# A delta-rule attention block with a mixture of experts on eight cores: all pieces of work of the four quarters in a new order

## The chip, the cores and the metric

One Trainium2 chip, all eight cores, each with its own 2 of the 16 sequences and no traffic between them. The metric is the device time of the slowest core in microseconds (us). A core has five engines, each with its own queue that runs in order: TensorE (PE in the rows; its weight loads are PEld), VectorE (DVE), ScalarE (ACT), GpSimd (POOL) and SyncE (SP), which here issues all DMAs. They wait for each other through semaphores.

## The reference

Input x is 16 x 512 x 128. It is a transformer block: x + attention(layernorm(x)), then x + experts(layernorm(x)).

```python
k = short_conv(x @ Wk.T + bk, conv_k)          # q, v in the same way; 4 taps; v goes through silu
k = k / (norm(k) + 1e-6)                       # per head of 8 channels, q too
b = sigmoid(x @ Wbeta.T + bbeta)[..., None] * k
def step(carry, xs):                           # chunks of the sequence, with the state W_t, W_avg
    T = tril(Bi @ KiT, k=-1)
    Ui = inv(eye + T) @ (Vi - Bi @ W_t)
    W_new = W_t + KiT @ Ui
    W_avg_new = coef1 * W_avg + coef2 * W_t + KiT @ (Ui * w_i)
    O_i = Qi @ W_avg * a + Qi @ W_t * c + T_mat * (Qi @ KiT) @ Ui
o = rms_norm(O) * rms_w;  x = x + o @ Wout.T + bout
# experts: softmax over 8 logits, the 2 best kept, silu(gate) * up, down; and a shared expert of width 352 behind a sigmoid
```

## The kernel before

A core's 512 tokens of 2 sequences are worked in four quarters of 128 tokens a sequence. Each quarter has three stages: the preparation, the recurrence with the state, and the experts. The stages of different quarters overlap: while the recurrence of quarter c runs, the experts of quarter c - 1 and the preparation of quarter c + 1 run beside it.

**Preparation.** Layer norm (`ln1`, `xn1`: VectorE, the root on ScalarE), then thirteen pieces `prep` that share one PSUM bank, `ps_prep`: the transposed input (L583, split into two halves by L831 on ScalarE and L1089 on VectorE), four projections k, q, v, beta (L561 to L563, three passes each; ScalarE writes them with L842 and L844 or, for beta, the tanh of L849), norms (L591, root L853), two scales (L596, applied by VectorE in L1128), four `gram` pieces (L604, copied to `G` by L860) and the keys (L599, L903). VectorE convolves (`conv`, `convv`, three L1097 each), ScalarE squares (L872). `inverse` (L1115, L1116) makes reciprocal norms on VectorE and ScalarE widens them (L883). GpSimd makes `mix` (L1348, L1349), `values` (L1357) and fifteen `cross` pieces (L1371), whose sums over a head the gram pieces make.

**Solve.** Thirty VectorE instructions a quarter put the triangular inverse into X: for each of 15 steps a multiply (`tmp`, L1148) and an add (`X`, L1150), of 480 columns at first and 32 at last. Both operands of both lie in SBUF. The first waits for all cross pieces and for the values.

**Recurrence.** Eight links a quarter in two halves j. A link is `u` (L628, L634 on TensorE, `Uh` by L913 on ScalarE) and `w` (L643 on TensorE, `Wm` by L1168 on VectorE, from PSUM). The first `u` waits for the solve. Beside it: `usum` on GpSimd (UF, UZ: L1406, L1408), `Z`, scores `S` (L617; ST L1162 on VectorE), `blocks` (KX L894 on ScalarE, QX L1379 on GpSimd), `stage` (QZ L1392 on GpSimd), `rep` and `spread`, outputs `O` (L678, L920), root-mean-square norm, `oT` (L708) and `xout` (L715, added to x by VectorE L1213), `ln2` and `xn2` (the root is L866 again, the normalisation L1059).

**Experts.** `ffn` has 39 pieces a quarter: x2T (L736, L950, L1267), the logits, fifteen pairs of gate and up (L561 to L563; silu on ScalarE L969, product on VectorE L1271), six down pieces (L756, L760, L764) whose results ScalarE weights (L964). GpSimd sums them (L479 to L483), in the last quarter VectorE. `route` on VectorE picks the two best.

**Two more kinds.** `split` 0 and 1 split the weights into a rounded high part and the rest. Part 1 is that of the experts: ScalarE rounds 3850 columns to `w_high` (L821) and GpSimd subtracts them to `w_low` (L1418); both read SBUF only. A `warm` piece is work for TensorE with no use of its own:

```python
def keep_warm():
    for _ in range(2):
        pe.matmul(ps_f[0][:, 0:P], ident, ident, start=True, stop=True)
```

The result is read by no one. `ident` is a part of `c_all`, for whose DMA TensorE waits before anything else (`pe.wait_ge(const_in, 16)`).

**What sets the order.** A table, `PLACES`, gives each piece one place from 0 to 627. Every engine goes through the same list and issues its own share of each piece, so the place decides before what a piece stands on each of its engines, and waits between engines are added where data or buffers need them:

```python
def order():
    items = []
    for kind, places in PLACES.items():
        ...
        items += zip(places, instances)
    return [item for _, item in sorted(items)]
```

Of the kernel before, what the change touches and what calls it, by code (L numbers as in the profile page):

```python
# [164 lines left out]
def per(items, who):  # L165
# [16 lines left out]
    conv=(11, 25, 87, 103, 174, 189, 333, 340),
    values=(13, 100, 310, 397),
    cross=(14, 15, 16, 17, 19, 20, 21, 22, 23, 28, 29, 32, 46, 47, 52, 88, 90, 91, 138, 140, 141, 147, 167, 179,
    180, 195, 196, 209, 210, 211, 265, 266, 274, 279, 281, 282, 284, 286, 287, 288, 289, 304, 306, 311, 331, 348,
    349, 350, 372, 373, 387, 388, 391, 392, 393, 394, 395, 403, 404, 405),
    convv=(27, 105, 227, 386),
    inverse=(34, 111, 205, 363),
    solve=(40, 41, 43, 44, 45, 51, 54, 55, 56, 58, 59, 62, 63, 70, 72, 73, 74, 77, 80, 81, 82, 84, 85, 92, 93, 94,
# [1317 lines left out]
```

## Time and profile before

| | before |
|---|---|
| median of 3 runs | 266.05 us (265.82 to 266.94) |
| span of the profiled execution, slowest core | 264.9 us (all cores 259.5 to 264.9) |
| TensorE busy | 209.4 us, 79% |
| VectorE busy | 180.8 us, 68% |
| ScalarE busy | 143.7 us, 54% |
| GpSimd busy | 89.7 us, 34% |

The profiled execution has no time of its own beside its span; the median of the runs is 1.15 us above the span, which is what lies around it (start and end of the program). The chain that ended last is 52% TensorE and 25% VectorE, and goes back and forth between them, so no one engine's busy time is the bound.

### The profile page before, as it was taken

What the parts mean: (1) busy time and instruction counts of PE and PEld (TensorE: products, weight loads), DVE (VectorE), ACT (ScalarE), POOL (GpSimd) and SP (SyncE); (2) the same over time, 40 slices, a digit from 0 to 9 for tenths busy, and PEclk for the clock granted to TensorE, in tenths of its full rate; (3) what the DMA queues carried; (4) which work ended last, traced back from release to release, by engine and by line L of the source; (5) the groups of instructions that cost most, each with busy time, mean ns of one, the idle gap of its engine ahead of it and who ended that gap; (6) DMA issues with size and microseconds to landing.
All of it is one profiled execution on the core that took longest, in us unless ns stands there. A gap on an engine that the chain in (4) does not pass through costs nothing.

```text
span 264.9 us, 6555 instructions; the slowest of 8 cores (259.5 to 264.9 us)
## 1 busy us (share of the span) xinstructions
PE 209.4 (79%) x2448; PEld 166.4 (63%) x2448; DVE 180.8 (68%) x461; ACT 143.7 (54%) x360; POOL 89.7 (34%) x146
## 2 busy tenths in 40 slices
PE   0667643429897685999999899999889999759892
PEld 0546212427554562776998658879658899649882
DVE  4455199996579988778898895799776452346422
ACT  2377248125544475755788586458656427455352
POOL 4002914900579002840403486260570010630000
PEclk9999795755999568699999999999999999968997
DMA  6992000000000000011200002020000000000000
GB/s 104 316 319 101 0 0 2 0 0 0 4 4 2 0 2 0 2 27 28 50 5 0 2 13 60 4 52 0 2 24 0 2 4 4 0 20 2 1 0 20
DMA packets 6719, 7.79 MB, mean 29 GB/s; under 512 B 2592, under 2 KB 5792, under 8 KB 6432
## 3 DMA queue, kind: packets, MB, share of 16 engines
q1 hardware_dynamic: 6688, 7.38, 10.0%
q8 instruction: 19, 0.31, 0.5%
q14 instruction: 12, 0.10, 0.1%
HBM read 6.07 MB, written 1.31 MB: 28 GB/s over the span
## 4 chain that ended last, share of the span: by engine, by line
PE 52%; DVE 25%; ACT 9%; issue 8%; DMA 2%; POOL 2%; SPq 0%; ACTq 0%; DVEq 0%; POOLq 0%
DVE tmp L1148 9%; PE ps_f L561 7%; DVE X L1150 7%; PE ps_f L562 5%; PE ps_f L563 5%; PE ps_prep L604 4%; PE ps_a L634 4%; DVE cv L1097 3%; PE ps_f L760 2%; DMA c_all<-in_consts 2%; PE ps_w L643 2%; PE ps_f L756 2%; PE ps_b L617 2%; PE ps_f L771 2%; POOL G L1371 2%
## 5 line engine op out<-in xcount | busy, mean ns | idle before, releaser
L1148 DVE TENSOR_TENSOR tmp<-G,X 128x480 f32<-128x480 f32 (+14 forms) x60 | 38.7, 645 | 7.3 <-POOL G L1371 5.7
L561 PE MATMUL ps_f<-x2T_high,w_low 128*128 128x256 f32 (+1 forms) x106 | 36.5, 345 | 1.0 <-issue 1.0
L1271 DVE TENSOR_TENSOR hid<-silu,ps_f 128x256 f32<-128x256 f32 x51 | 21.3, 418 | 17.0 <-PE ps_f L563 8.8
L1150 DVE TENSOR_TENSOR X<-X,tmp 128x480 f32<-128x480 f32 (+14 forms) x60 | 30.1, 502 | 1.2
L562 PE MATMUL ps_f<-x2T_low,w_high 128*128 128x256 f32 (+1 forms) x106 | 31.0, 292 | 0.0
L563 PE MATMUL ps_f<-x2T_high,w_high 128*128 128x256 f32 (+1 forms) x106 | 30.8, 290 | 0.0
L969 ACT ACTIVATE silu<-ps_f 128x256 f32<-128x256 f32 x51 | 19.5, 384 | 19.8 <-PE ps_f L563 19.2
L561 PE MATMUL ps_prep<-xT_high,w_low 128*128 128x256 f32 x16 | 8.3, 516 | 20.6 <-ACT pre L844 14.5
L1371 POOL TENSOR_TENSOR G<-X,K 128x240 f32<-128x240 f32 (+14 forms) x60 | 24.3, 441 | 0.3
L964 ACT ACTIVATE wsum<-ps_f,mixw 128x128 f32<-128x128 f32 x63 | 17.9, 371 | 11.5 <-PE ps_f L760 11.0
L561 PEld LDWEIGHTS ps_f<-x2T_high,w_low 128*128 128x128 f32 (+1 forms) x106 | 20.3, 192 | 5.9 <-issue 4.6
L1097 DVE SCALAR_TENSOR_TENSOR cv<-pre,w_all,cv 128x256 f32<-128x256 f32 x36 | 18.4, 514 | 4.4 <-ACT pre L844 3.5
L562 PEld LDWEIGHTS ps_f<-x2T_low,w_high 128*128 128x128 f32 (+1 forms) x106 | 20.5, 194 | 1.1 <-issue 1.1
L1348 POOL TENSOR_SCALAR beta<-beta 128x256 f32<-128x256 f32 x4 | 1.6, 405 | 57.6 <-DVE K L1128 57.6
L479 POOL TENSOR_TENSOR wsum<-wsum 128x512 f32<-128x512 f32 x6 | 7.9, 1308 | 39.0 <-ACT wsum L964 39.0
L771 PE MATMUL ps_f<-c_all 128*128 128x128 f32 x96 | 20.9, 383 | 0.0
L604 PE MATMUL ps_prep<-G,c_all 128*128 128x480 f32 x32 | 18.0, 648 | 3.5 <-POOL G L1371 2.0
L563 PEld LDWEIGHTS ps_f<-x2T_high,w_high 128*128 128x128 f32 (+1 forms) x106 | 20.6, 194 | 0.2
L771 PEld LDWEIGHTS ps_f<-c_all 128*128 128x128 f32 x96 | 19.2, 289 | 1.7 <-issue 1.5
L561 PEld LDWEIGHTS ps_prep<-xT_high,w_low 128*128 128x128 f32 x16 | 4.3, 268 | 23.2 <-ACT pre L844 16.3
L860 ACT COPY G<-ps_prep 128x480 f32<-128x480 f32 x16 | 9.0, 560 | 15.5 <-PE ps_prep L604 15.5
L913 ACT ACTIVATE Uh<-ps_a,c_all 64x128 f32<-64x128 f32 x32 | 11.5, 361 | 10.4 <-PE ps_a L634 9.5
(192 smaller groups left out, 506.3 us busy)
## 6 DMA issues: line engine op xcount, KB each, us to landing
whole<-in_split SPq DMA_DIRECT2D x1, 1925.0 KB, 12.1
w_all<-in_weights SPq DMA_DIRECT2D x1, 1216.0 KB, 16.6
UX<-u_rows SPq DMA_DIRECT2D x16, 64.0 KB, 2.0
c_all<-in_consts SPq DMA_DIRECT2D x1, 516.0 KB, 12.9
u_rows<-KTb SPq DMA_DIRECT2D x2, 256.0 KB, 15.8
out_y<-x SPq DMA_DIRECT2D x4, 128.0 KB, 1.7
xin<-in_x SPq DMA_DIRECT2D x1, 384.0 KB, 14.8
c_all<-in_consts SPq DMA_DIRECT2D x1, 339.0 KB, 6.4
```

The lines of the kernel that those rows point to most:

```text
L561: pe.matmul(o, lhs[1], rhs[0], start=True, stop=False)
L562: pe.matmul(o, lhs[0], rhs[1], start=False, stop=False)
L563: return pe.matmul(o, lhs[0], rhs[0], start=False, stop=True)
L604: mm = pe.matmul(ps_prep[:, 0:GCOLS], blockones, G[:, v, r * GCOLS:(r + 1) * GCOLS], start=True, stop=True)
L771: pe.matmul(ps_f[0][:, 0:P], ident, ident, start=True, stop=True)
L964: ins = act.activation(wsum[:, j % 2, e, :], bank[:, (e % 4) * D:(e % 4 + 1) * D], ACT.Copy, scale=mixw[:, j, e:e + 1])
L969: act.activation(silu[:, k % 2, :], bank[:, 0:FREE], ACT.Silu).then_inc(ffn_act, 1)
L1097: ins = dve.scalar_tensor_tensor(out=cv[:, u, x_], in0=pre[:, u, x_, :, j:j + TOK], scalar=convw[:, x_, j:j + 1], in1=cv[:, u, x_], op0=AL ...
L1148: solve_chain.step(dve.tensor_tensor(tmp[:, :, :, 0:m], over(Ts, 1, 2), over(Xu[:, :, :, s], 3, m), ALU.mult))
L1150: ins = dve.tensor_tensor(Xu[:, :, :, s + 1:], Xu[:, :, :, s + 1:], tmp[:, :, :, 0:m], ALU.add)
L1271: dve.tensor_tensor(hid[:, k, :], silu[:, k % 2, :], bank[:, 0:FREE], ALU.mult).then_inc(ffn_dve, 1)
L1371: pool.tensor_tensor(G[:, u, OFF[s]:OFF[s] + NCH * m].rearrange("p (c t) -> p c t", c=NCH), Bc[:, :, s + 1:], over(Kc[:, :, s], 2, m), ALU ...
```

## The change

Only the numbers in `PLACES` change: the same pieces with the same instructions stand at other places, on every engine. Two lines of the table show its form:

```diff
-    split=(2, 69),
+    split=(16, 92),
-    warm=(5, 7, 8, 24, 30, 31, 33, 48, 49, 50, 61, 78, 79, 99, 104, 109, 110, 113, 114, 162, 190, 213, 214, 215),
+    warm=(0, 9, 11, 12, 14, 15, 17, 19, 22, 23, 30, 33, 56, 57, 58, 91, 93, 95, 109, 132, 197, 213, 214, 215),
```

What that does is seen in the order of the instructions. The first is the beginning of TensorE's queue. `ps_f<-c_all` is a warm piece (two instructions of identity by identity), `ps_prep<-c_all,xn` the transposition of quarter 0's input. Before:

```order
L554 UNCONDITIONAL_BRANCH
L583 MATMUL ps_prep<-c_all,xn 128x128 x2
L771 MATMUL ps_f<-c_all 128x128 x2
L561 MATMUL ps_prep<-xT_high,w_low 128x256
L562 MATMUL ps_prep<-xT_low,w_high 128x256
L563 MATMUL ps_prep<-xT_high,w_high 128x256
L771 MATMUL ps_f<-c_all 128x128 x4
```

And now:

```order
L554 UNCONDITIONAL_BRANCH
L771 MATMUL ps_f<-c_all 128x128 x16
L583 MATMUL ps_prep<-c_all,xn 128x128 x2
L561 MATMUL ps_prep<-xT_high,w_low 128x256
L562 MATMUL ps_prep<-xT_low,w_high 128x256
L563 MATMUL ps_prep<-xT_high,w_high 128x256
L771 MATMUL ps_f<-c_all 128x128 x4
```

Eight warm pieces (16 instructions) moved ahead of the first transposition.

The second place is ScalarE's queue around the rounding of the experts' weights, `w_high<-whole 128x3850`. `xT_high` is the transposed input of quarter 1, `cv` and `pre` its projections, `Uh` the first links of quarter 0's recurrence. Before:

```order
L860 COPY G<-ps_prep 128x480 x4
L903 COPY KTb<-ps_prep 32x2x128 x4
L831 ACTIVATE xT_high<-ps_prep 128x4x2x32
L821 CAST w_high<-whole 128x3850
L894 COPY KX<-K 32x4x32 x4
L842 ACTIVATE cv<-ps_prep,tap_bias,w_all 128x256
L844 ACTIVATE pre<-ps_prep,w_all 128x2x128
L842 ACTIVATE cv<-ps_prep,tap_bias,w_all 128x256
```

And now:

```order
L844 ACTIVATE pre<-ps_prep,w_all 128x2x128
L872 ACTIVATE sq<-cv 128x256 x2
L849 ACTIVATE beta<-ps_prep,half_bbeta 128x256
L853 ACT_TABLE_LOAD
L853 ACTIVATE norm<-ps_prep 128x128
L821 CAST w_high<-whole 128x3850
L913 ACTIVATE Uh<-ps_a,c_all 64x128
L883 ACTIVATE sq<-norm,c_all 128x2x64 x4
```

The rounding went from before quarter 1's projections to behind its norms, right ahead of quarter 0's first `Uh`. On GpSimd the subtraction that follows it now stands behind both QX and both QZ of quarter 0:

```order
L1371 TENSOR_TENSOR G<-X,K 128x16
L1357 TENSOR_TENSOR X<-cv,beta 128x256
L1392 TENSOR_TENSOR QZ<-Q,c_all 128x128
L1379 TENSOR_TENSOR QX<-Q,c_all 128x512 x2
L1392 TENSOR_TENSOR QZ<-Q,c_all 128x128
L1418 TENSOR_TENSOR w_low<-whole,w_high 128x3850
```

Before, the values (`X<-cv,beta`) stood ahead of the cross pieces (`G<-X,K`), and one QX and one QZ ahead of `w_low`. On VectorE the end of quarter 0's solve is now followed by these, of which the norm arithmetic works from SBUF to SBUF and `Wm` from PSUM:

```order
L1148 TENSOR_TENSOR tmp<-G,X 128x32
L1150 TENSOR_TENSOR X<-X,tmp 128x32
L1115 TENSOR_SCALAR norm<-norm 128x128
L1116 RECIPROCAL norm<-norm 128x128
L1168 TENSOR_TENSOR Wm<-ps_w,c_all 128x256
```

Before, two convolutions and `Wm` stood between the solve and the norm arithmetic; now those convolutions stand within the solve, between its steps 4 and 5.

The third place is near the end of ScalarE's queue: `rstd<-rstd,eps` is the root of the last quarter's second layer norm, `wsum` the weighted sums of quarter 2's experts, `oT` the last quarter's outputs. Now it reads:

```order
L964 ACTIVATE wsum<-ps_f,mixw 128x128 x9
L935 COPY oT<-ps_b 128x256
L964 ACTIVATE wsum<-ps_f,mixw 128x128 x4
L866 ACTIVATE rstd<-rstd,eps 128x2
L964 ACTIVATE wsum<-ps_f,mixw 128x128 x5
L950 CAST x2T_high<-ps_f 128x256
```

Before, all nine sums behind `oT` stood ahead of the root; five of them moved behind it.

## Rows read from the trace of the kernel before

**Rows 1.** Windows: length, busy PE, PEld, DVE, ACT, POOL (instructions), PE clock, DMA, GB/s.
```profile
33.00:58.00 25.00, 8.39 (x30) 5.78 (x30) 24.03 (x33) 10.81 (x20) 11.05 (x4) 0.69 0.00 1
125.00:150.00 25.00, 24.71 (x338) 21.42 (x336) 21.87 (x58) 19.15 (x57) 6.43 (x10) 1.00 0.07 14
```

**Rows 2.** Timeline, TensorE at the start: start, duration, engine, line, what, count, idle before.
```profile
8.87 0.69 PE L583 MATMUL ps_prep<-c_all,xn 128*128 128x128 f32 x2 [8.87 <-DMA c_all<-in_consts]
...
11.43 1.91 PE L771 MATMUL ps_f<-c_all 128*128 128x128 f32 x8
...
25.08 1.50 PE L771 MATMUL ps_f<-c_all 128*128 128x128 f32 x12
```

**Rows 3.** Timeline at the first instructions of quarter 0's solve.
```profile
32.56 1.26 POOL L1379 TENSOR_TENSOR QX<-Q,c_all 128x512 f32<-128x512 f32 x1
32.64 2.07 DVE L1148 TENSOR_TENSOR tmp<-G,X 128x480 f32<-128x480 f32 x1 [5.72 <-POOL G L1371]
...
33.78 0.41 POOL L1392 TENSOR_TENSOR QZ<-Q,c_all 128x128 f32<-128x128 f32 x1
```

**Rows 4.** Timeline where the experts' weights are split.
```profile
39.67 3.41 ACT L821 CAST w_high<-whole 128x3850 fp32r<-128x3850 f32 x1
...
43.16 8.48 POOL L1418 TENSOR_TENSOR w_low<-whole,w_high 128x3850 fp32r<-128x3850 f32 x1 [8.96 <-ACT w_high L821]
43.48 8.40 DVE L1148 TENSOR_TENSOR tmp<-G,X 128x224 f32<-128x224 f32 x1
```

**Rows 5.** Timeline: quarter 0's q convolution and two projections in a row.
```profile
14.98 1.53 DVE L1097 SCALAR_TENSOR_TENSOR cv<-pre,w_all,cv 128x256 f32<-128x256 f32 x3 [0.82 <-ACT pre L844]
15.00 0.58 PE L561 MATMUL ps_prep<-xT_high,w_low 128*128 128x256 f32 x1 [1.02 <-ACT pre L844]
...
17.03 0.58 PE L561 MATMUL ps_prep<-xT_high,w_low 128*128 128x256 f32 x1 [1.02 <-ACT pre L844]
```

**Rows 6.** Timeline of quarter 1's beta and norms.
```profile
57.85 0.58 PE L561 MATMUL ps_prep<-xT_high,w_low 128*128 128x256 f32 x1 [8.44 <-ACT pre L844]
...
58.90 0.47 ACT L849 ACTIVATE beta<-ps_prep,half_bbeta 128x256 f32<-128x256 f32 x1 [1.10 <-PE ps_prep L563]
...
60.25 1.28 ACT L853 ACT_TABLE_LOAD   x1
...
61.54 0.28 ACT L853 ACTIVATE norm<-ps_prep 128x128 f32<-128x128 f32 x1
```

**Rows 7.** Timeline of VectorE: solve, the multiply of step 5, the add of step 14.
```profile
40.31 0.49 DVE L1148 TENSOR_TENSOR tmp<-G,X 128x320 f32<-128x320 f32 x1
...
58.13 0.22 DVE L1150 TENSOR_TENSOR X<-X,tmp 128x32 f32<-128x32 f32 x1
```

**Rows 8.** Timeline: cross pieces, quarter 0's recurrence and two links, quarter 1's solve and recurrence.
```profile
26.80 5.81 POOL L1371 TENSOR_TENSOR G<-X,K 128x240 f32<-128x240 f32 x15
...
58.66 0.41 PE L628 MATMUL ps_a<-c_all,X 128*128 128x128 f32 x1
...
67.18 0.36 ACT L913 ACTIVATE Uh<-ps_a,c_all 64x128 f32<-64x128 f32 x1 [2.80 <-PE ps_a L634]
...
69.38 0.36 ACT L913 ACTIVATE Uh<-ps_a,c_all 64x128 f32<-64x128 f32 x1 [1.51 <-PE ps_a L634]
...
77.55 0.72 DVE L1148 TENSOR_TENSOR tmp<-G,X 128x480 f32<-128x480 f32 x1
...
101.58 0.33 PE L628 MATMUL ps_a<-c_all,X 128*128 128x128 f32 x1 [1.90 <-DVE X L1150]
```

**Rows 9.** Timeline at the last quarter's second layer norm.
```profile
229.07 0.93 PE L764 MATMUL ps_f<-w_all,hid 128*128 128x128 f32 x6
...
230.80 0.17 DVE L1221 RECIPROCAL rstd<-rstd 128x2 f32<-128x2 f32 x1 [2.06 <-ACT rstd L866]
231.00 1.80 DVE L1059 TENSOR_SCALAR x2n<-x,mv,rstd 128x128 f32<-128x128 f32 x2
...
232.95 0.41 PE L736 MATMUL ps_f<-c_all,x2n 128*128 128x128 f32 x2 [2.94 <-DVE x2n L1059]
```

More of the change, by code:

```diff
@@ L182 @@
[L182 to L189, printed above, removed]
[5 rows of a table removed]
@@ L215 @@
-    store=(219, 498, 504, 592),
-    ffn=(225, 229, 231, 235, 237, 238, 244, 246, 247, 252, 253, 254, 259, 262, 264, 268, 276, 277, 291, 292, 295,
[7 rows of a table removed]
-    route=(233, 400, 522, 590),
-    bias=(236, 240, 448, 542),
+    ln1=(3, 43, 48, 50),
+    xn1=(10, 46, 145, 255),
+    split=(16, 92),
+    mix=(4, 94, 198, 400),
+    prep=(20, 21, 24, 26, 41, 42, 49, 51, 62, 66, 67, 68, 69, 70, 71, 72, 73, 87, 88, 120, 124, 149, 160, 162, 163,
+    164, 175, 176, 177, 178, 193, 207, 229, 233, 248, 276, 281, 287, 291, 297, 307, 318, 322, 333, 371, 381, 384,
@@ new lines @@
+    429, 445, 463, 470, 480),
+    warm=(0, 9, 11, 12, 14, 15, 17, 19, 22, 23, 30, 33, 56, 57, 58, 91, 93, 95, 109, 132, 197, 213, 214, 215),
+    carry=(13, 63, 83, 296),
+    conv=(25, 28, 78, 79, 191, 194, 347, 348),
+    values=(44, 136, 328, 449),
+    cross=(5, 6, 7, 8, 18, 27, 31, 32, 34, 35, 36, 37, 38, 39, 40, 113, 114, 115, 122, 123, 125, 126, 134, 135, 138,
+    146, 157, 158, 169, 174, 208, 211, 212, 236, 237, 260, 261, 263, 265, 266, 267, 268, 270, 271, 272, 408, 409,
+    411, 412, 416, 417, 418, 419, 424, 425, 426, 428, 447, 450, 452),
@@ new lines @@
+    convv=(29, 131, 241, 379),
+    inverse=(45, 112, 222, 375),
+    solve=(53, 54, 60, 61, 64, 65, 74, 75, 76, 77, 80, 81, 84, 85, 86, 89, 90, 97, 98, 99, 100, 101, 102, 103, 104,
[5 rows of a table added]
+    silu=(55, 137, 273, 404),
+    blocks=(52, 59, 206, 302, 353, 354, 430, 531),
+    stage=(47, 82, 262, 343, 362, 396, 554, 555),
+    usum=(96, 181, 210, 329, 394, 456, 457, 566),
+    u=(111, 117, 121, 128, 130, 142, 148, 159, 218, 225, 230, 238, 243, 254, 282, 300, 361, 369, 373, 378, 387, 397,
+    423, 442, 499, 503, 510, 514, 526, 537, 551, 561),
@@ new lines @@
+    w=(116, 119, 127, 129, 139, 144, 150, 202, 224, 227, 234, 240, 247, 259, 292, 317, 366, 372, 376, 383, 391, 410,
+    435, 478, 501, 507, 512, 521, 532, 542, 556),
+    S=(118, 151, 242, 319, 382, 458, 517, 562),
+    Z=(140, 143, 161, 231, 244, 264, 308, 370, 399, 432, 460, 511, 518, 527, 565),
+    rep=(133, 168, 185, 251, 487, 519, 520, 564),
+    spread=(141, 180, 189, 398, 488, 522, 523, 563),
+    O=(147, 179, 283, 330, 433, 471, 552, 571),
+    osquare=(182, 332, 476, 572),
+    osum=(199, 336, 477, 573),
@@ L226 @@
+    onorm=(209, 342, 497, 577),
+    oT=(216, 346, 500, 578),
+    xout=(223, 360, 502, 580),
+    ln2=(226, 363, 504, 581),
+    xn2=(228, 365, 506, 584),
+    store=(434, 625, 626, 627),
+    ffn=(232, 235, 239, 245, 246, 249, 250, 252, 253, 256, 257, 258, 269, 277, 278, 279, 288, 289, 293, 294, 295,
[7 rows of a table added]
+    route=(274, 427, 553, 620),
+    bias=(1, 2, 323, 484),
 )
```

27 lines of the change are left out of this document (removed), and 24 rows, old and new, of tables (ffn, solve).

## The prediction

> **What bounds the kernel now.** I read the windows first, then the timeline of the first 80 us, then the chain of waits and the timeline of the last 40 us. From 125 to 150 us TensorE is busy for 24.71 of 25 us,; from 33 to 58 us it is busy for 8.39 us only, while VectorE is busy for 24.03 us [rows 1]. So the program has a first part (to about 100 us) that is a chain of latencies through the preparation and the triangular solve of quarters 0 and 1, a middle in which TensorE hardly rests, and a last part that is a chain again. A delay in the first part is passed on through the middle nearly whole: TensorE has no rest there that could take it up. The profiled execution has a span of 264.9 us; the median of the runs is 266.05 us, 1.15 us more. I work out changes of the span and add them to the median.
>
> **The start on TensorE (costs).** Before, TensorE's first work after the constants land, at 8.87 us, is the transposition of quarter 0's input, and the rest of the preparation hangs on it link by link [rows 2]. Now eight keep-warm pieces stand ahead of it, each two multiplications of the identity with itself; the trace records four passes for each piece, so 32 passes. They need the same constants, so they can't begin earlier. Eight passes took 1.91 us at 11.43 us, 0.24 us a pass, and twelve took 1.50 us at 25.08 us, 0.125 us a pass [rows 2]. Bounds: 32 x 0.125 = 4.0 us and 32 x 0.24 = 7.7 us. The engine ran at the slow pace at 11 us and at the fast one after its long run of passes around 20 to 25 us, so I take twelve slow and twenty fast: 2.9 + 2.5 = 5.4 us. Two small things go the other way: the transposition comes at a running engine (0.25 us less), and before, eight passes stood between the first two projections and made the second late by 0.36 us. Three small things cost: ScalarE now squares quarter 0's q before the beta tanh (0.4 us), and layer-norm statistics of quarter 1 stand ahead of the reciprocal norms on VectorE and wait for a root on ScalarE (0.5 us). Sum: about 5.6 us, 4 to 8. The solve of quarter 0 starts at 32.64 us before [rows 3], so at 38.2 us now.
>
> **GpSimd beside the solve (costs).** The solve's multiplies and adds read two operands from SBUF. At 32.64 us the first took 2.07 us, while GpSimd made QX (1.26 us) and QZ (0.41 us), though the same multiply of quarter 1 took 0.72 us: VectorE stood until both were done [rows 3, 8]. Now GpSimd does QZ, QX, QX, QZ in a row after the values, 3.3 us. I take 3.4 us of standing, 2.0 us more than now; the lower bound is one QX, 1.3 us, if VectorE gets in between. The Trainium skill ("SBUF — State Buffer", the section Who interferes with whom) says that whoever starts first holds the pair for that one instruction, so that VectorE could get in after the first; that would take up to 2 us off the cost. The rows show it standing through two. The second QX, which came later in the solve before, is then out of the way.
>
> **w_low, the long piece of GpSimd (moved).** Before, ScalarE rounds the experts' weights at 39.67 us (3.41 us), GpSimd starts the subtraction at 43.16 us and runs 8.48 us, and the solve's multiply that meets it takes 8.40 us [rows 4], where its neighbours in size take 0.49 us or less [rows 7]. So 8.0 us of the first part is this stall. Now the rounding stands on ScalarE behind the norms of quarter 1. Is VectorE out of the solve by then? Both sides hang on quarter 1's projections, which I time from quarter 0's: from one projection's matmul to the next 2.03 us, and VectorE starts the q convolution together with the next projection, both as soon as ScalarE has written q [rows 5]. Let v be the end of ScalarE's write of the values' projection.
> ScalarE: two squares of 0.42 us to v + 0.84; the beta matmul starts at v and its tanh 1.05 us later, 0.47 us long, to v + 1.57; table load 1.28 us; root 0.28 us, to v + 3.17; rounding 3.41 us; w_low starts at v + 6.7 [rows 4, 6]. No table load is in front of this tanh, since the silu before it left the right one, as at 58.90 us [rows 6].
> VectorE: q convolution from v - 2.0 to v - 0.57; then steps 5 to 14 of the solve, 20 instructions, from 0.49 us down to 0.22 us, mean 0.355 us and 0.02 us apart, 7.5 us, and a small copy, 0.1 us [rows 7]. The last add would start at v + 6.8, and quarter 1's norm arithmetic, two operations from SBUF to SBUF, at v + 7.0.
> So w_low comes 0.1 to 0.3 us too early: the last add, or else the norm arithmetic that stands ahead of Wm, meets it and stands 8.4 us. The stall of before isn't hidden; it stands at the last link instead of the middle one. It is a race with a margin less than half a microsecond, and the slowest of eight cores counts.
> The Trainium skill ("ScalarE: Activation LUTs", what ACT_TABLE_LOAD costs) adds a drain of about 1.38 us to each switch; with it w_low would start at v + 8.1, after the solve, and the race would be won. Here the root starts 1.29 us after the table load does, with no such drain to be seen [rows 6].
>
> **Where the first part ends.** The solve starts at 38.2 us; standing, first multiply and the rest to quarter 1's transposed input take 3.4 + 0.65 + 0.65 + 1.28 + 1.22 + 0.43 = 7.6 us, to 45.8 us; three projections of 2.03 us bring v to 51.9 us; w_low runs from 58.6 to 67.1 us. The state recurrence of quarter 0 starts at 67.4 us where it started at 58.66 us: +8.7 us. Part comes back. Before, 20 warm passes stand among the first links; now nearly none. A link takes 2.2 us (Uh at 67.18, then 69.38 us), so Uh of the fourth is at about 67.9 + 3 x 2.2 + 1.6 for the scores and scales put between = 76.1 us. GpSimd then makes the sums (1.0 us), all fifteen cross pieces (5.81 us) and the values (0.72 us): quarter 1's solve starts at 84 us, before 77.55 us: +6.5 us [rows 8]. From there to quarter 1's recurrence it was 24.0 us; GpSimd's QX, QX and two bias adds are gone from beside it, worth some 2 us, so 22 us: 106 us for 101.58 us, +4.4 us.
>
> **The middle.** TensorE's pieces are the same, so the time is the same where it never rests. What changes is where it must wait for the solves. In the last quarter one expert piece (16 passes, 2 x 1.16 us), the transposition and projection of the output (0.4 + 0.71 us) now stand behind the quarter's first link instead of ahead of it, where the solve is what TensorE waits for: +2 us, with bounds from -3 to +4 us for all the middle. Routing now comes after the up pieces; ScalarE needs its result only at the first down piece, and 2.0 us of it lies beside TensorE's 2.2 us there.
>
> **The tail (gains).** At the last layer norm VectorE waits 2.06 us for a root that ScalarE makes in 0.3 us, because it stands behind five weighted sums, and the normalisation then takes 1.80 us, with GpSimd's sums beside it; TensorE has its last piece at 229.07 + 0.93 us and starts again at 232.95 us [rows 9]. Now the root stands ahead of those five sums: 1.7 us earlier, and the normalisation is through before GpSimd begins, which I put at 1.2 us more: TensorE's pause of 2.9 us goes, -2.9 us. All after it is one chain to the end.
>
> Sum: 4.4 + 2 - 2.9 = +3.5 us, so 269.5 us.
>
> **The rivals.** (a) The race is won (so too if a table load kept ScalarE longer than the row shows): w_low starts after the norm arithmetic, at v + 7.1 or later, and its 8.5 us lie beside operations with an operand in PSUM, which GpSimd does not hold up. For: the margin is small. Against: the sum above, and that each of eight cores must win it. Then the recurrence starts at 59 us, quarter 1's solve at 78.3 us (bound by w_low's end at 67.1, mix 1.2, sums, cross pieces and the scores), its recurrence at 99.5 us, -2 us; with the middle's +1 and the tail's -2.9: 262.5 us, faster. (b) Race lost, but the middle takes the delay up: TensorE's 99% busy holds waits inside it (it waits there for the solves twice), and the new order hides them, -3 us for the middle in place of +2: 264.5 us. (c) The warm passes stay slow (7.7 us) and the middle loses too (+4): 4.4 + 2.3 + 4 - 2.9, 274 us. (d) It does nothing: the late parts absorb all, 266 us.
>
> **How the numbers follow.** My forecast 0.48, (a) 0.2, (b) 0.12, (c) 0.1, (d) 0.1. The forecast's own range is 267 to 272 us. To leave out no more than 2 in 10 the range must take in (a): 262 to 273.5 us. What a measurement here tells from no change is 0.5%, 1.3 us. Faster: (a) 0.17, (b) 0.09 and a little of the rest, 0.3. Same: 0.14. Slower: 0.56.
>
> **What will show it.** The first transposition at 13 to 16.5 us and not at 8.9; the first solve multiply over 2 us long at about 38 us; one add or norm operation of VectorE of about 8.5 us beside w_low, near 59 us; quarter 1's solve starting near 84 us; TensorE's pause before the last x2T under 1 us. The forecast is wrong if w_low meets no operation from SBUF (then a), or if the time from quarter 1's recurrence to the last x2T, 131.4 us before, changes by more than 4 us.

## The result and the profile after

The changed kernel takes 267.92 us where the kernel before, run beside it, takes 266.01 us (medians). The ratio is 1.009 (95% interval 1.006 to 1.013): slower by about 0.9%. The forecast was 269.5 us, its own range 267 to 272 us. The profiled execution of the changed kernel took 267.5 us, its span 265.7 us on core 5. In one of the eight executions of the changed kernel, and further down in two of six of e2, two of eight of e10 and one of six of e11, a group of cores ran slower: the medians count these executions (without them they would be 267.7, 261.1, 260.8 and 256.7 us), the ratios do not.

How the eight cores stand comes first. The view lists span and mean granted clock of each core; before:

```profile
...
core 7: 264.9 us, clock 0.896
die 0 (median of its cores): 260.8 us, clock 0.906
die 1 (median of its cores): 260.9 us, clock 0.901
```

and after:

```profile
...
core 5: 265.7 us, clock 0.880
...
die 0 (median of its cores): 264.6 us, clock 0.887
die 1 (median of its cores): 265.1 us, clock 0.885
```

The medians of the dies are 4 us apart, the slowest cores 0.8 us. The time is that of the slowest core, and core 7 of before, from which all rows ahead of the prediction come, was 4 us behind its neighbours. That execution is not quite the usual one. Over the eleven executions of before that ran beside e1 to e4 the median core takes 261.8 us and the slowest 264.5 us, and over seven of the changed kernel 264.0 and 265.9 us: 2.1 and 1.4 us apart. So each step below is read on the slowest cores (7 before, 5 after) and, as "median", over all eight.

Windows of the changed kernel, which answer to [rows 1] (length, busy PE, PEld, DVE, ACT, POOL, TensorE's clock, DMA, GB/s):

```profile
33.00:58.00 25.00, 15.07 (x52) 7.89 (x52) 16.43 (x30) 13.75 (x29) 7.97 (x17) 0.57 0.00 0
125.00:150.00 25.00, 24.80 (x328) 20.53 (x327) 22.49 (x64) 17.84 (x48) 7.77 (x12) 1.00 0.09 21
```

TensorE is as busy in the window from 125 to 150 us as before. In the first part VectorE is busy for 16.4 of 25 us where it was for 24.0, since its long standing has left this window, and TensorE's granted clock is 0.57 instead of 0.69. Timeline of TensorE at the start (start, duration, engine, line, what, count, idle before and its releaser), for [rows 2]:

```profile
8.72 6.48 PE L771 MATMUL ps_f<-c_all 128*128 128x128 f32 x32 [8.72 <-DMA c_all<-in_consts]
...
15.04 0.38 PE L583 MATMUL ps_prep<-c_all,xn 128*128 128x128 f32 x2
```

32 keep-warm passes of 0.20 us stand between the constants and the first transposition. GpSimd and VectorE at the first instructions of quarter 0's solve, for [rows 3]:

```profile
37.74 0.41 POOL L1392 TENSOR_TENSOR QZ<-Q,c_all 128x128 f32<-128x128 f32 x1
37.87 3.60 DVE L1148 TENSOR_TENSOR tmp<-G,X 128x480 f32<-128x480 f32 x1 [5.70 <-POOL X L1357]
38.11 2.49 POOL L1379 TENSOR_TENSOR QX<-Q,c_all 128x512 f32<-128x512 f32 x2
40.55 0.42 POOL L1392 TENSOR_TENSOR QZ<-Q,c_all 128x128 f32<-128x128 f32 x1
```

The multiply begins 0.13 us behind the first QZ and ends when the fourth instruction of GpSimd has ended, 3.60 us long on all eight cores. Where w_low meets VectorE, for [rows 4]:

```profile
60.30 8.37 POOL L1418 TENSOR_TENSOR w_low<-whole,w_high 128x3850 fp32r<-128x3850 f32 x1 [19.34 <-ACT w_high L821]
60.55 8.19 DVE L1150 TENSOR_TENSOR X<-X,tmp 128x32 f32<-128x32 f32 x1
...
68.80 0.47 PE L628 MATMUL ps_a<-c_all,X 128*128 128x128 f32 x1 [9.49 <-DVE X L1150]
```

An add of 0.22 us stands 8.19 us, and TensorE idles 9.49 us for it ahead of quarter 0's recurrence. On five cores it is this last add, on the other three the multiply ahead of it (8.35 us). Between the solve's start and that point stands this row of VectorE:

```profile
47.26 0.42 DVE L1089 TENSOR_TENSOR xT_low<-ps_prep,xT_high 128x256 fp32r<-128x256 f32 x1 [2.51 <-ACT xT_high L831]
```

The solve stands still for 2.51 us, because quarter 1's transposed input is not there yet. On TensorE it comes behind the Gram passes and the keys, and two pairs of Gram passes take 1.97 us each at a granted clock of 0.59, where they took 1.07 us before, at 0.93. Then quarter 1's solve and recurrence, for [rows 8]:

```profile
77.66 0.36 ACT L913 ACTIVATE Uh<-ps_a,c_all 64x128 f32<-64x128 f32 x1 [1.58 <-PE ps_a L634]
...
78.98 4.79 POOL L1371 TENSOR_TENSOR G<-X,K 128x240 f32<-128x240 f32 x9
...
84.42 1.62 POOL L1371 TENSOR_TENSOR G<-X,K 128x96 f32<-128x96 f32 x6
...
87.08 0.42 DVE L1168 TENSOR_TENSOR Wm<-ps_w,c_all 128x256 f32<-128x256 f32 x1 [1.63 <-PE ps_w L643]
...
88.14 0.69 DVE L1162 TENSOR_TENSOR ST<-ps_b,c_all 128x512 f32<-128x512 f32 x1 [0.63 <-PE ps_b L617]
...
88.75 0.65 DVE L1148 TENSOR_TENSOR tmp<-G,X 128x480 f32<-128x480 f32 x1
...
110.69 0.33 PE L628 MATMUL ps_a<-c_all,X 128*128 128x128 f32 x1 [0.46 <-DVE X L1150]
```

The cross pieces are through at 86.0 us, but the first multiply begins at 88.75 us: ahead of it in VectorE's order stand the Wm of the third link of quarter 0's second half, and ST. Between the last cross piece and the multiply lie 1.2 us on four cores and 2.4 to 2.7 us on the other four. The last layer norm, for [rows 9]:

```profile
234.30 0.29 ACT L866 ACTIVATE rstd<-rstd,eps 128x2 f32<-128x2 f32 x1 [1.07 <-DVE rstd L1054]
234.59 0.94 PE L764 MATMUL ps_f<-w_all,hid 128*128 128x128 f32 x6
...
234.83 0.60 DVE L1059 TENSOR_SCALAR x2n<-x,mv,rstd 128x128 f32<-128x128 f32 x2
...
235.57 0.41 PE L736 MATMUL ps_f<-c_all,x2n 128*128 128x128 f32 x2
```

The root comes 0.03 us behind the variance, the normalisation takes 0.60 us instead of 1.80, and TensorE goes on without a pause. What follows also runs at another clock. Eight microseconds from there, before:

```profile
233.00:241.00 8.00, 6.49 (x31) 5.74 (x32) 3.58 (x19) 4.80 (x10) 1.12 (x3) 0.57 0.05 16
```

and after:

```profile
235.60:243.60 8.00, 6.15 (x46) 5.36 (x47) 3.06 (x9) 6.18 (x14) 3.33 (x5) 1.00 0.05 16
```

31 matmul rows at a granted 0.57 (between the 1.2 and the 2.4 GHz level) against 46 at full clock.

The stretches in one table; "median" is the median over the eight cores after less that before, for the last three of each core's own length of the stretch:

| stretch | slowest core before, after | difference | median difference | forecast |
|---|---|---|---|---|
| quarter 0's solve starts | 32.64, 37.87 | +5.2 | +4.8 | +5.6 |
| quarter 0's recurrence starts | 58.66, 68.80 | +10.1 | +9.9 | +8.7 |
| quarter 1's solve starts | 77.55, 88.75 | +11.2 | +11.7 | +6.5 |
| quarter 1's recurrence starts | 101.58, 110.69 | +9.1 | +8.5 | +4.4 |
| from there to the last down piece | 127.5, 123.9 | -3.6 | -1.5 | +2 |
| that piece to the last x2T | 3.88, 0.98 | -2.9 | -2.9 | -2.9 |
| last x2T to the last down piece of all | 26.1, 24.3 | -1.9 | -1.0 | 0 |

### The profile page after: what moved, and what is told of

Same layout as the page of the kernel before. It is cut to its first block, busy times and chain, and to the rows that moved or that the text cites. A ratio compares the mean times of both kernels' runs of the same rounds, so it can differ in the third digit from the quotient of the medians.

```text
span 265.7 us, 6553 instructions; the slowest of 8 cores (262.4 to 265.7 us)
## 1 busy us (share of the span) xinstructions
PE 209.0 (79%) x2448; PEld 163.4 (61%) x2448; DVE 172.1 (65%) x461; ACT 142.4 (54%) x358; POOL 87.1 (33%) x146
## 3 DMA queue, kind: packets, MB, share of 16 engines
q1 hardware_dynamic: 6688, 7.38, 10.1%
## 4 chain that ended last, share of the span: by engine, by line
PE 55%; DVE 18%; ACT 15%; issue 7%; DMA 2%; POOL 1%; SPq 0%; ACTq 0%; DVEq 0%; POOLq 0%
DVE X L1150 7%; PE ps_f L561 6%; PE ps_prep L604 5%; PE ps_f L563 4%; PE ps_f L562 4%; PE ps_a L634 4%; DVE tmp L1148 4%; PE ps_f L771 3%; PE ps_f L760 3%; PE ps_f L756 3%; PE ps_w L643 2%; DMA c_all<-in_consts 2%; PE ps_b L617 2%; PE ps_prep L596 2%; PE ps_prep L561 2%
## 5 line engine op out<-in xcount | busy, mean ns | idle before, releaser
L561 PE MATMUL ps_f<-x2T_high,w_low 128*128 128x256 f32 (+1 forms) x106 | 35.1, 331 | 1.4 <-ACT wsum L964 1.0
L1150 DVE TENSOR_TENSOR X<-X,tmp 128x480 f32<-128x480 f32 (+14 forms) x60 | 33.9, 565 | 1.6
L1148 DVE TENSOR_TENSOR tmp<-G,X 128x480 f32<-128x480 f32 (+14 forms) x60 | 28.8, 480 | 7.6 <-POOL X L1357 5.7
L771 PE MATMUL ps_f<-c_all 128*128 128x128 f32 x96 | 18.2, 362 | 8.7 <-DMA c_all<-in_consts 8.7
L771 PEld LDWEIGHTS ps_f<-c_all 128*128 128x128 f32 x96 | 17.3, 274 | 9.4 <-DMA c_all<-in_consts 8.7
L604 PE MATMUL ps_prep<-G,c_all 128*128 128x480 f32 x32 | 19.8, 707 | 3.8 <-ACT G L860 3.8
L1406 POOL TENSOR_TENSOR UF<-Uh 128x128 f32<-128x128 f32 x8 | 4.4, 550 | 47.8 <-ACT Uh L913 47.8
L628 PE MATMUL ps_a<-c_all,X 128*128 128x128 f32 x32 | 9.8, 305 | 11.0 <-DVE X L1150 11.0
L1168 DVE TENSOR_TENSOR Wm<-ps_w,c_all 128x256 f32<-128x256 f32 x31 | 13.0, 420 | 7.4 <-PE ps_w L643 7.0
L760 PE MATMUL ps_f<-w_all,hid 64*128 64x128 f32 x112 | 16.2, 284 | 0.0
```

The costliest lines, as they stand in the source:

```text
L561: pe.matmul(o, lhs[1], rhs[0], start=True, stop=False)
L604: mm = pe.matmul(ps_prep[:, 0:GCOLS], blockones, G[:, v, r * GCOLS:(r + 1) * GCOLS], start=True, stop=True)
L760: mm = pe.matmul(bank[:, e * D:(e + 1) * D], hid[r, E + e, cols], wdown[r, E + PAIRS * part + e, :], start=False, stop=e == PAIRS - 1, ski ...
L1148: solve_chain.step(dve.tensor_tensor(tmp[:, :, :, 0:m], over(Ts, 1, 2), over(Xu[:, :, :, s], 3, m), ALU.mult))
L1150: ins = dve.tensor_tensor(Xu[:, :, :, s + 1:], Xu[:, :, :, s + 1:], tmp[:, :, :, 0:m], ALU.add)
```

## The experiments

All times are medians, the ratios are to the kernel before run on the same chip beside them.

| run | what | us | ratio, 95% interval |
|---|---|---|---|
| changed | | 267.9 | 1.009, 1.006 to 1.013 |
| e1 | changed, no keep-warm ahead of the first transposition | 262.9 | 0.989, 0.985 to 0.992 |
| e2 | changed, w_low behind the inverse norms | 262.0 | 0.983, 0.978 to 0.987 |
| e3 | first part of before, rest changed | 263.3 | 0.989, 0.984 to 0.993 |
| e4 | before, last root ahead | 260.7 | 0.980, 0.976 to 0.984 |
| e5 | e4 and w_low behind the inverse norms | 259.0 | 0.974, 0.970 to 0.977 |
| e6 | e1 and e2 together | 257.1 | 0.964, 0.960 to 0.969 |
| e7 | changed, scores behind the solve's start | 268.5 | 1.012, 1.008 to 1.016 |
| e8 | changed, w_low in eight instructions | 261.7 | 0.986, 0.981 to 0.990 |
| e9 | e1 and e8 together | 256.8 | 0.966, 0.962 to 0.971 |
| e10 | e4 and w_low in eight | 261.2 | 0.979, 0.976 to 0.983 |
| e11 | e6, the eight keep-warm pieces left out | 256.9 | 0.964, 0.961 to 0.968 |

**e1: the start.** `pieces` is the list that the order function returns; `behind(a, b)` takes a out and puts it right behind b.

```diff
+    for part in reversed(range(8)):
+        behind((0, ("warm", part)), (0, ("prep", 7)))
```

> The changed order, with its eight leading keep-warm pieces put behind the scaling of quarter 0's q on TensorE; nothing else moves. Theory A (the start is a chain and its delay goes through to the end): the first transposition is back at 8.6 to 9 us from 14.4, quarter 0's solve starts at 32 to 33 us instead of 37.2, quarter 1's recurrence at 103 to 105 instead of 108.2, and the time is 263 to 264 us, 4 to 5 less than the changed kernel's 267.9, and 2 to 3 less than before. Theory B (the middle takes such a delay up, as it took up part of the first part's): the solve starts as early, but the time is 266.5 to 267.5. Theory C (the passes at the start pay for themselves through TensorE's clock): the projections behind them run slower, the solve starts only 2 to 3 us earlier, time 265.5 to 266.5.

Measured: transposition at 8.3 us, solve at 33.8, quarter 1's recurrence at 102.0 (medians), 262.9 us. Theory A: 5.0 us of time. The solve itself starts 3.4 us earlier, its first multiply takes 2.4 to 3.1 us instead of 3.60, and quarter 0's recurrence starts 5.1 us earlier. The solve started 1.4 us later than before's because the eight pieces now stood ahead of the first Gram piece; e11 comes back to that.

**e2: the race.**

```diff
                     pool.wait_ge(w_high_in, 2)
+                    pool.wait_ge(inverse_ready, done(Step(0, 1).at(1)))
```

> The changed order, with one wait more: GpSimd begins w_low only when VectorE has finished the inverse norms of quarter 1 (it starts about 1.5 to 2.5 us later than now). Theory A (the race decides: w_low meets a solve add or multiply and stands VectorE for 8.2 us): no VectorE operation near 60 us is longer than 1 us, quarter 0's recurrence starts at 60 to 62 us instead of 68.4, but quarter 1's cross pieces stand behind w_low, so its solve starts at 80 to 83 us instead of 88.0, and the time is 262 to 264 us, against 267.9. Theory B (the recurrence of quarter 0 is not what the rest hangs on, GpSimd's row of mix, sums and cross pieces is, and w_low ends 2 us later): the recurrence starts early, quarter 1's solve at 87 to 90 us, time 267 to 270.

Timeline of core 7:

```profile
61.04 0.33 PE L628 MATMUL ps_a<-c_all,X 128*128 128x128 f32 x1 [1.06 <-DVE X L1150]
61.16 0.95 DVE L1116 RECIPROCAL norm<-norm 128x128 f32<-128x128 f32 x1
...
62.25 8.34 POOL L1419 TENSOR_TENSOR w_low<-whole,w_high 128x3850 fp32r<-128x3850 f32 x1 [21.93 <-DVE norm L1116]
```

w_low starts about 1.8 us later (61.6 against 59.8, median) and no operation of VectorE stands beside it: recurrence at 60.4 instead of 68.4, quarter 1's solve at 80.4 instead of 88.0, time 262.0 us. Theory A. Of the 8.0 us, 5.9 us reach the end by the medians.

This run also showed something else. On six cores the first multiply stood 3.60 us as in the changed kernel; on cores 0 and 6, with VectorE again 0.13 to 0.14 us behind QZ, the engines took turns. Core 6:

```profile
36.18 0.41 POOL L1392 TENSOR_TENSOR QZ<-Q,c_all 128x128 f32<-128x128 f32 x1
36.32 0.79 DVE L1148 TENSOR_TENSOR tmp<-G,X 128x480 f32<-128x480 f32 x1 [5.72 <-POOL X L1357]
36.55 3.31 POOL L1379 TENSOR_TENSOR QX<-Q,c_all 128x512 f32<-128x512 f32 x2
37.14 1.60 DVE L1150 TENSOR_TENSOR X<-X,tmp 128x480 f32<-128x480 f32 x1
```

The multiply took 0.79 us, and the two QX 3.31 us instead of 2.49. Hence e8 and e10.

**e3: where the middle's time went.**

```diff
+    cut = (1, ("u", 0, 0))
+    first, rest = order(PLACES), order(LATER)      # before's places, the changed ones
+    first = first[:first.index(cut)]
+    return first + [piece for piece in rest if piece not in first]
```

> The order of before up to the first link of quarter 1's recurrence, and behind it what is left in the changed order. Theory A (parts add up: first part +8.5 us by the marks, middle -2, tail -3 to -4): quarter 1's recurrence starts at 100 us (median of cores) as in before, the last transposition for the experts at 223 to 225 us, time 259.5 to 262.5 us. Theory B (the changed middle only seems shorter because it starts late, when the solves it waits for are closer): the changed middle costs as much as before's, only the tail gains: 262.5 to 264. Theory C (the changed middle costs 2 us, as the prediction had it, and the trace's gain is the late start alone): 264.5 to 266.

Measured 263.3 us, the range of theory B; but that hangs on cores 4 and 6, which lost 4 us near the end at a granted clock of 0.89 (last section). Over the six executions the median core takes 256.7 us, 5.1 less than before's. Quarter 1's recurrence starts at 97.8 us (before 99.7), and from there to the last down piece of the third experts' quarter it takes 126.7 us, median of the cores, where before takes 125.6 and the changed kernel 124.2. So the changed middle behind before's first part costs 1.1 us, and behind its own saves 1.5. The pieces that before has not yet done at the seam (two of the sums of U, a QX, and the mixing and first three cross pieces of quarter 2, among others) must then be done in the middle; that this makes the 2.5 us was not tested by itself.

The marks say where the difference lies. From quarter 1's first link to quarter 2's it is 44.9 us here, 42.1 in the changed kernel and 44.2 before (medians); from there to the end of the same down piece both changed orders take 82.8 us, before 82.3. The first of these stretches on core 0, in e3 and then in the changed kernel:

```profile
97.27:141.86 44.59, 41.51 (x530) 32.35 (x530) 35.14 (x102) 29.65 (x79) 17.12 (x29) 0.95 0.08 17
107.50:149.53 42.03, 40.33 (x533) 31.94 (x534) 35.91 (x105) 29.36 (x77) 16.92 (x29) 1.00 0.08 18
```

TensorE has as much to do in both, 529 and 533 matmul rows (a window can take in a row of its neighbour). In e3 it idles 2.7 to 3.1 us there, in the changed kernel 1.5 to 2.0; and it is busy for longer, 41.5 to 42.2 us against 40.3 to 40.5 (41.8 on core 2). In the first 6 us of the stretch its granted clock is 0.50 to 0.81 on the eight cores of e3, and 1.00 in the changed kernel but for core 2 (0.76). So the undone pieces have a rival, the clock, which goes with about half of the difference.

**e4: the last root.**

```diff
+    behind((3, ("ln2", 0)), (3, ("xout", 0)))
```

> The kernel before, with one piece moved: the last layer norm's statistics and root stand ahead of the last two down pieces of the third experts' quarter (so ahead of ScalarE's five weighted sums), as in the changed order. Theory A (that root is what TensorE's pause of 2.9 us hangs on): the pause in front of the last x2T falls below 1 us, the granted clock stays high through the gate pieces behind it, time 2.5 to 4 us less than before: 262 to 263.5. Theory B (only the wait for the root goes, 1.7 us, and the normalisation still stands beside GpSimd's sums): 264 to 264.7. Theory C (the weighted sums are then late and hold back what follows): 265.5 to 266.5.

Timeline of core 6, the slowest, and its window behind it:

```profile
228.31 0.29 ACT L873 ACTIVATE rstd<-rstd,eps 128x2 f32<-128x2 f32 x1 [1.08 <-DVE rstd L1061]
228.60 0.93 PE L771 MATMUL ps_f<-w_all,hid 128*128 128x128 f32 x6
...
229.58 0.41 PE L743 MATMUL ps_f<-c_all,x2n 128*128 128x128 f32 x2
```

```profile
229.60:237.60 8.00, 6.15 (x45) 5.27 (x46) 4.43 (x21) 6.13 (x14) 3.33 (x5) 1.00 0.05 16
```

The pause is 0.05 us instead of 2.94, the clock behind it 1.00 instead of 0.57. The time, 260.7 us, is 5.6 us below before's, more than theory A's 2.5 to 4: by the marks of the median core it is 3.6 us in this stretch (2.9 of pause, 0.7 behind it), and the slowest core of this execution was 2 us behind its fellows, where before's was 4 us. Over all executions the median core gains 4.6 us (261.8 to 257.2) and the slowest core 5.6 (264.5 to 258.9); where the 1 us between 3.6 and 4.6 comes from, the marks do not show. One moved piece is worth more than the whole change cost.

**e5 and e6: do the costs add?** e5 is e4 with the wait of e2, e6 has the edits of e1 and e2.

> The kernel before with two edits: the last root ahead of the last two down pieces (as in e4, 260.7 us) and GpSimd's w_low held until VectorE has made the inverse norms of quarter 1 (as in e2). Theory A (w_low's standing is on the path in before too): no add or multiply of quarter 0's solve stands over 8 us; quarter 0's recurrence starts at 50 us instead of 58.4, w_low runs from about 54.5 to 63, quarter 1's solve starts at 72 to 73.5 us instead of 76.4, and the time is 256.5 to 258 us. Theory B (GpSimd's row binds quarter 1's solve, and w_low now ends 12 us later on that row): quarter 1's solve starts at 76 to 78 us, time 260 to 262.

In e5 nothing of the solve stands 8 us any more and quarter 0's recurrence starts at 49.8 us instead of 58.2 in e4. But quarter 1's solve starts at 74.3 instead of 77.1 and its recurrence at 97.4 instead of 100.5: of 8.4 us, 3.0 are left, 1.8 in the time. That is 1 us short of theory A. The held w_low meets another operation of VectorE, on all eight cores: a copy of two columns for a layer norm, 0.17 us long in e4. Core 0:

```profile
54.37 8.31 POOL L1426 TENSOR_TENSOR w_low<-whole,w_high 128x3850 fp32r<-128x3850 f32 x1 [20.06 <-DVE norm L1123]
...
55.84 6.86 DVE L1061 COPY rstd<-mv 128x2 f32<-128x2 f32 x1
```

It takes 5.6 to 7.1 us, and the Wm of the next link stands behind it. Quarter 1's solve then starts 1.9 us behind the cross pieces (74.3, 72.4), right behind a Wm, where in e4 it started 0.2 us behind them (77.1, 76.9). Theory B's mechanism is there too: w_low ends at 62.5 us (50.3 in e4) on the same GpSimd row as the mixing, sums and cross pieces, which end only 4.5 us earlier for 8.4 us gained at the recurrence. What each of the two takes was not separated.

> The changed order with both edits of e1 (262.9 us) and e2 (262.0 us): no keep-warm pieces ahead of the first transposition, and w_low after quarter 1's inverse norms. The changed kernel was 267.9. Theory A (the two costs stand one after the other on one chain): they add, quarter 0's recurrence starts at 55 to 56 us, quarter 1's at 95 to 96.5, time 256.5 to 258 us. Theory B (beyond the first of them something else binds the end): 260 to 262 us.

They add, to within 1 us: 5.0 + 5.9 = 10.9 expected of the sum, 10.8 measured (4.8 + 6.6 and 10.6 without the slower executions); recurrences at 55.6 and 94.6 us. Theory A.

**e7: quarter 1's solve at 88 instead of 84.**

```diff
+    behind((0, ("S", 1)), (1, ("solve", 1)))
+    pieces.remove((1, ("prep", 8)))
+    pieces.insert(pieces.index((0, ("O", 0))), (1, ("prep", 8)))
```

> The changed order with two moves in the stretch from 80 to 90 us: the second scores of quarter 0 (TensorE's eight passes and VectorE's ST) behind the first multiply and add of quarter 1's solve, and the first Gram piece of quarter 1 ahead of quarter 0's first output on TensorE. Theory A (my forecast of 84 us missed these two: the solve waits for the Gram copy and stands behind ST in VectorE's order): quarter 1's solve starts at 86.0 to 86.6 us, right behind the last cross piece, instead of 88.0 (median of the cores), its recurrence 1 to 2 us earlier than 108.2, time 266 to 267 against 267.9. Theory B (the rest of the solve waits for the later Gram pieces and for TensorE anyway): the solve starts early, its recurrence at 107.5 to 108.5, time 267.5 to 268.5.

Timeline of VectorE on core 5:

```profile
87.62 0.42 DVE L1177 TENSOR_TENSOR Wm<-ps_w,c_all 128x256 f32<-128x256 f32 x1 [2.27 <-PE ps_w L652]
87.96 0.65 DVE L1157 TENSOR_TENSOR tmp<-G,X 128x480 f32<-128x480 f32 x1
```

Both theories had the solve start early, and it doesn't (88.0 us, median): with ST and the Gram copy out of the way the first multiply follows on the Wm of the third link of quarter 0's second half, which stands ahead of it in VectorE's order and hangs on TensorE. Quarter 1's recurrence is at 109.2 us, 1.0 later, and the time 268.5 us is the same as 267.9 within the intervals. My guess at the two pieces did not come out, but the run does not clear ST either. The moved Gram piece takes TensorE 1.07 us ahead of that very link, whose first pass goes from 85.08 us in the changed kernel to 86.08 here (core 5), so one move took ST away and the other made Wm late. A kernel with ST alone moved, or with the solve ahead of that link, was not run.

**e8, e9, e10: w_low in eight instructions.**

```diff
+                    for k in range(8):
+                        cols = slice(a + (b - a) * k // 8, a + (b - a) * (k + 1) // 8)
+                        part = pool.tensor_tensor(w_low[:, cols], whole[:, cols], w_high[:, cols], ALU.subtract)
+                    part.then_inc(experts_split, 1)
```

> The changed order, with w_low made in eight GpSimd instructions over an eighth of the columns each, in a row, instead of one. Theory A (VectorE stands through a row of GpSimd instructions, as its first solve multiply stood 3.60 us through four): one VectorE operation of about 8 us near 60 us again, quarter 0's recurrence at 68 to 69 us, time 267.5 to 269. Theory B (GpSimd holds SBUF for one instruction only and VectorE gets in between): no VectorE operation there is longer than 1.4 us, a few are about 1.1 us, quarter 0's recurrence starts at 62 to 65 us, time 264 to 266 us.

Core 0 of e8 (the five of w_low that start in this window are one row):

```profile
60.52 5.84 POOL L1420 TENSOR_TENSOR w_low<-whole,w_high 128x481 fp32r<-128x481 f32 x5 [19.80 <-ACT w_high L821]
60.53 1.26 DVE L1148 TENSOR_TENSOR tmp<-G,X 128x32 f32<-128x32 f32 x1
61.82 1.12 DVE L1150 TENSOR_TENSOR X<-X,tmp 128x32 f32<-128x32 f32 x1
62.86 1.25 DVE L1115 TENSOR_SCALAR norm<-norm 128x128 f32<-128x128 f32 x1
```

Theory B: each operation waits for one instruction of GpSimd and then gets in, on all eight cores. Recurrence at 62.2 us, time 261.7 us, 6.2 us less than with one instruction and even below the expected 264 to 266.

> The changed order without the leading keep-warm pieces (e1) and with w_low in eight instructions (e8), without any wait added. Theory A (VectorE gets in between GpSimd's instructions on every core): w_low starts at 54 to 55 us, the four operations of VectorE that meet it stand about 1.2 us each, quarter 0's recurrence starts at 57 to 58.5 us, where e6 had 55.6, but w_low ends at 63.5 to 64.5 instead of 65.1, so quarter 1's solve starts where e6's did (74 to 76) and the time is 256 to 258.5 us, as e6's 257.1. Theory B (who gets in is chance, as with the first multiply): on some cores one operation stands over 3 us, and the time, which is the slowest core's, is 259.5 to 262 us.

e9 takes 256.8 us, as e6 (257.1): theory A, though quarter 1's solve starts at 77.0 us, 1 us beyond the expectation.

> The order of e4 (the kernel before with the last root moved; 260.7 us), with w_low in eight instructions in its old place, in the middle of quarter 0's solve. Theory A (VectorE gets in after every instruction of GpSimd): no multiply or add stands over 1.4 us; eight of them stand about 1.2 us in place of one that stands 8.4; they are 3.7 us of work by themselves, so the stall costs 9.6 - 3.7 = 5.9 us instead of 8.0, quarter 0's recurrence starts about 2 us earlier than 58.2, and the time is 258 to 259.3 us. Theory B (in the solve's row VectorE stands through several of them, as it did through QZ and QX): operations of 2 to 9 us, no gain, 260 to 261.5 us.

Core 0 of e10:

```profile
40.98 10.46 POOL L1427 TENSOR_TENSOR w_low<-whole,w_high 128x481 fp32r<-128x481 f32 x8 [7.66 <-ACT w_high L828]
41.20 1.30 DVE L1157 TENSOR_TENSOR X<-X,tmp 128x288 f32<-128x288 f32 x1
```

The turns are as theory A has them, eight operations of 1.2 to 1.4 us. The gain is not: both engines lose by them (w_low takes 10.46 us instead of 8.4), quarter 0's recurrence starts 1.0 us earlier instead of 2, and the time, 261.2 us, is e4's 260.7 within the intervals, in the range of theory B. Cutting helps where few operations meet the long one, as at the end of the solve, and hardly where it meets a row of them.

**e11: the keep-warm pieces left out.** Eight pieces of TensorE (32 passes) are not in the program; nothing uses their results.

> e6 (the changed order, w_low after quarter 1's inverse norms; 257.1 us), with the eight keep-warm pieces left out of the program instead of moved: their results are used nowhere. In e6 they stand right ahead of quarter 0's first Gram piece, and the solve waits for its copy. Theory A (they only cost): the first Gram piece starts at 30 us instead of 32, quarter 0's solve at 32 to 32.5 us instead of 34.0, quarter 1's recurrence 1 to 2 us earlier than 94.6, time 255 to 256.5 us. Theory B (they pay by the clock that TensorE is granted in the Gram pieces and projections behind them, or the first multiply meets more of GpSimd's row, which ends where it did): the solve's second step starts where it did, time 256.8 to 258 us.

256.9 us: the same as e6, theory B. The solve starts at 32.6 us instead of 34.0, but its first multiply stands 3.6 us where it stood 2.9 (GpSimd's row ends only 0.7 us earlier), and on core 2 the later Gram pieces run slow:

```profile
31.64 1.07 PE L607 MATMUL ps_prep<-G,c_all 128*128 128x480 f32 x2 [1.78 <-ACT G L863]
...
33.37 1.97 PE L607 MATMUL ps_prep<-G,c_all 128*128 128x480 f32 x2 [0.65 <-ACT G L863]
```

The second pair takes 1.97 us where the first took 1.07. Moved or left out, the pieces make no difference that is measured here: what they cost in the changed kernel, they cost by standing ahead of the first transposition.

## Why the prediction came out as it did

The time lies 1.6 us under the forecast and inside its own range, on the side it named. The sum is nearer than its steps: the first part cost 4 us more than forecast and the middle 3.5 us less (medians), and that these two nearly cancel is luck.

- **Start.** Forecast +5.6 us at quarter 0's solve, measured +5.2 on the slowest cores, +4.8 by the median. The 32 passes took 6.48 us on core 5 (5.20 to 6.72 over the cores), between the bounds of 4.0 and 7.7 and 1.1 above the 5.4 I took; the small items, which were to add 0.2 net (the four that are listed come to 0.3), gave 1.0 back (the transposition was 6.2 us late, the solve 5.2). e1 gives 5.0 us back in the time.
- **GpSimd beside the solve.** Forecast 3.4 us of standing and then the multiply's own 0.65; measured 3.60 us in all, so 2.9 us of standing, on all cores: [rows 3] against the row above. The Trainium skill ("SBUF — State Buffer", Who interferes with whom) has the port pair that the two engines share held for the whole instruction by whoever issues first. By that VectorE gets in after one instruction; the changed kernel shows it standing through four, while e8, e10 and two cores of e2 show it let in after one. Both happen, and which of them does was not settled.
- **From the solve's start to quarter 1's values: missed.** Forecast 7.6 us to quarter 1's transposed input, by adding up VectorE's operations; measured 9.8 us (37.87 to 47.68 us). The input hung on TensorE's row with the Gram passes, not on the solve (the row of xT_low above). So v, the end of ScalarE's write of the values' projection, came at 53.8 us (core 5) and not at 51.9, w_low at 60.3 and not 58.6, and the recurrence 1.0 us (median) to 1.4 us later than forecast.
- **The race.** Forecast: w_low 0.1 to 0.3 us too early for the last add or the norm arithmetic. It was 0.25 us ahead of the last add on core 5, and all eight cores lost. From v, w_low started 6.5 us later where I had 6.7 (the terms listed add to 6.5), and the last add 6.8 us later, as forecast. e2 shows that 1.8 us more would have been enough. By the drain of 1.38 us that the Trainium skill ("ScalarE: Activation LUTs", What ACT_TABLE_LOAD costs) gives to each table switch, w_low would have started at about v + 8.1 us, an estimate, behind VectorE's last add. Here the root starts 1.29 us behind the start of the table load, as before, and the race was lost.
- **Quarter 1's solve: missed.** Forecast 84 us, measured 88.0 (median). The term "Uh of the fourth is at 76.1 us" was 1.4 us short (77.5, median), and 1.0 us of that is the later recurrence; the 8.7 us between the two were right (8.9 on core 5). The step from the cross pieces to the first multiply was left out: 86.0 us is the end of the cross pieces, 88.75 us the multiply on the slowest core, behind Wm and ST in VectorE's order. So the first part cost +8.5 us (median) and not +4.4. I had not read the order on VectorE there; e7 does not tell ST's share from Wm's.
- **The middle: missed.** Forecast +2 us, measured -1.5 (median) and -3.6 between the slowest cores. About 2 us of the latter are not the change at all: core 7 of before ran from 100 to 113 us at a granted clock of 0.74, the others at 1.00 (rows below). What I argued for the +2, a link that TensorE waits for in the last quarter, is not in the trace as a wait: from quarter 2's first link on TensorE idles 2.7 us where it idled 3.8, and the stretch is 0.5 us longer with 38 more matmul rows in it (1146, 1108). The saving lies ahead of it, between the first links of quarters 1 and 2 (44.2 to 42.1 us, with 34 rows fewer). In all the middle TensorE idles 1 us less, 4.4 instead of 5.4. e3 shows that the saving is not the middle order's alone, since behind another first part it is gone; whether the pieces already done or the clock make it is open. My own bound, no more than 4 us of change from quarter 1's recurrence to the last x2T, is passed: 131.4 to 124.9 us on the slowest cores (-6.5; 129.5 to 125.2, -4.4, by the median).
- **The tail.** The pause, -2.9 us, is right to a tenth, in the changed kernel and in e4. That TensorE's clock would stay up behind it was left out: the stretch behind it is another 1.0 us shorter (median; 0.7 in e4), which I put down to the clock.
- **Sum.** Forecast 4.4 + 2 - 2.9 = 3.5 us. By the median core 8.5 - 1.5 - 2.9 - 1.0 = 3.1 us, while the medians of the cores' spans differ by 4.3 (the medians of the stretches don't add exactly); between the slowest cores 0.8 us of span, and 1.9 us in the medians of the runs. Over all executions the median core has +2.1 us, so 1 to 2 us of these steps belong to the two executions that were profiled and not to the change.

Rival (a), the race won, is e2: 262.0 us where I had written 262.5 (its own terms, -2 + 1 - 2.9, give 262.1). Its steps are later than I had them, the recurrences at 60.4 and 100.7 us and not at 59 and 99.5, so that it fits so well is in part luck. Rival (b) had the right sign for the middle, (c) the wrong one, and (d) falls with the interval.

## What to carry to other kernels

Look up which operation of the other engine a long GpSimd instruction can meet, in both orders: here one of 8.4 us met VectorE in either, and a third operation in e5; moving it by 1.8 us was worth 5.9 us, and cutting it in eight was worth 6.2. Nothing that isn't needed belongs ahead of the first link of a chain of latencies (5.0 us), and a small root that the next stage waits for belongs ahead of the weighted sums that nobody waits for (5.6 us of time, 3.6 us in its own stretch). A long order is read on every engine that the next step stands in: of the miss of 4 us, 1.2 to 2.7 us were two instructions ahead of it on VectorE, and 1.0 to 1.4 us a stretch in which TensorE, and not the solve, set the pace. The best kernels here, e9, e11 and e6 (256.8 to 257.1 us), are 3.4 to 3.6% faster than the kernel before.
